# An attention and expert layer on one core: one speed flag per batch, slot table cleared early, tables loaded by head group, tiles one step later, expert rows added last

**Trace summary.** The page is one execution under the profiler, slowest core; times in us unless marked ns, Lnnn a source line. Parts: engine busy times, 40 slices in busy tenths (PEclk is TensorE's granted clock), DMA queues, the critical chain, the costliest instruction groups (busy, mean ns, idle before and its releaser), DMA issues.

```text
span 344.7 us, 13842 instructions
## 1 busy us (share of the span) xinstructions
PE 321.6 (93%) x5579; PEld 168.2 (49%) x5579; DVE 235.8 (68%) x655; ACT 296.6 (86%) x530; POOL 205.2 (60%) x271
## 2 busy tenths in 40 slices
PE   5888899989997999999999999999999999999965
PEld 5557424333332456555555655455555555553323
DVE  7998777686186627993499637993499628991663
ACT  1868798999997989999999988999989989999950
POOL 8446810777773366667666764567645767663740
PEclk9999999999999999999999999999999999999999
DMA  6494899841274555655454734555244626311722
GB/s 173 71 287 121 257 179 226 256 136 49 84 187 98 129 146 153 163 150 141 138 128 137 176 112 125 136 162 132 91 141 105 185 86 155 119 39 52 210 63 61
DMA packets 71596, 47.89 MB, mean 139 GB/s; under 512 B 31238, under 2 KB 65350, under 8 KB 71515
## 3 DMA queue, kind: packets, MB, share of 16 engines
q1 hardware_dynamic: 68347, 41.65, 47.5%
q0 software_dynamic: 2272, 4.69, 4.0%
q10 hardware_dynamic: 912, 0.66, 1.1%
HBM read 35.19 MB, written 11.98 MB: 137 GB/s over the span
## 4 chain that ended last, share of the span: by engine, by line
PE 54%; POOL 12%; DVE 9%; DMA 9%; SPq 6%; issue 5%; ACT 4%; POOLq 0%; ACTq 0%
PE ps L1476 19%; PE ps L1377 19%; PE ps L1410 9%; POOL xslot_dram L681 9%; PE ps L1423 5%; DMA xslot_dram<-free_rows 4%; ACT probs L843 3%; DVE ps L1016 2%; SPq L434 2%; DVE xn_row L904 2%; DMA xslot_dram<-xn_row,slot 2%; DMA xn_cols<-y_dram 1%; SPq L488 1%; POOL x_sb L696 1%; SPq L413 1%
## 5 line engine op out<-in xcount | busy, mean ns | idle before, releaser
L843 ACT ACTIVATE probs<-ps 128x512 f32<-128x512 f32 x384 | 201.1, 617 | 20.8 <-DVE ps L1016 16.0
L1476 PE MATMUL ps<-q_aug,k_aug 128*32 128x512 bf16 x2048 | 153.3, 380 | 4.1 <-ACT probs L843 1.4
L1377 PE MATMUL ps<-probs,v_aug 128*32 128x512 f32 x1024 | 132.4, 593 | 5.0 <-ACT probs L843 4.9
L1476 PEld LDWEIGHTS ps<-q_aug,k_aug 128*32 128x32 bf16 x2048 | 52.5, 96 | 107.3 <-ACT probs L843 60.2
L1016 DVE SCALAR_TENSOR_TENSOR ps<-ps,ndelta,toep 128x256 f32<-128x256 f32 (+2 forms) x160 | 74.2, 513 | 34.2 <-PE ps L1476 32.8
L1016 DVE SCALAR_TENSOR_TENSOR ps<-ps,toep 128x384 f32<-128x384 f32 (+2 forms) x160 | 64.0, 449 | 19.2 <-PE ps L1476 18.5
L847 ACT ACTIVATE probs<-ps 128x1024 f32<-128x1024 f32 x64 | 62.9, 1031 | 6.1 <-PE ps L1476 6.1
L713 POOL TENSOR_TENSOR gated<-gv_sb 128x256 f32<-128x256 f32 x39 | 28.4, 728 | 54.6 <-DVE gv_sb L1152 54.0
L687 POOL DMA_INDIRECT y_dram<-ytok,meta x39 | 39.2, 1005 | 13.8 <-DVE ytok L1163 8.3
L681 POOL DMA_INDIRECT xslot_dram<-xn_row,slot x32 | 31.2, 975 | 26.0 <-DMA xslot_dram<-free_rows 16.0
L1377 PEld LDWEIGHTS ps<-probs,v_aug 128*32 128x32 f32 x1024 | 30.2, 110 | 31.4 <-ACT probs L843 10.0
(11 more groups left out here) (143 smaller groups left out, 220.3 us busy)
## 6 DMA issues: line engine op xcount, KB each, us to landing
w_ring<-in_w_t SPq DMA_DIRECT2D x39, 256.0 KB
w_ring<-in_w_t SPq DMA_DIRECT2D x39, 128.0 KB, 3.4
q_aug<-parts_dram SPq DMA_DIRECT2D x144, 32.0 KB
k_aug<-parts_dram SPq DMA_DIRECT2D x48, 96.0 KB
toep<-ext_dram SPq DMA_DIRECT2D x4, 768.0 KB, 4.1
parts_dram<-room SPq DMA_DIRECT2D x8, 384.0 KB, 3.7
xslot_dram<-free_rows SPq DMA_DIRECT2D x4, 650.0 KB, 13.0
room<-xslot_dram SPq DMA_DIRECT2D x36, 64.0 KB
```

The source lines that it names most:

```text
L843: act.activation(p[:, j2 * CHUNK:(j2 + 1) * CHUNK], ps[:, bank + j2, :], ACT.Exp, scale=QSCALE).then_inc(probs_ready, 1)
L1377: last = mm(ps[32 * h:32 * h + VROW, PV_BANKS[c], :], v_aug[:, b * BLOCKS + j, at:at + VROW], probs[:, (g % 2) * HG + h, j2 * CHUNK:(j2 + ...
L1476: last = mm(ps[strip:strip + 32, score_bank(it, g, h) + j2, :], k_aug[:, h, j * P + strip:j * P + strip + 32], q_aug[:, h, c * CHUNK:(c + ...
```

**Timings so far.**

| what | value |
|---|---|
| median of three runs | 344.78 us (344.24 to 344.88) |
| the profiled execution, its own time | 346.46 us |
| its span in the profile | 344.7 us |
| granted TensorE clock over the span | 1.0 |
| TensorE (PE) busy | 321.6 us, 93% |
| ScalarE (ACT) busy | 296.6 us, 86% |
| VectorE (DVE) busy | 235.8 us, 68% |
| GpSimd (POOL) busy | 205.2 us, 60% |

**Task.**

```python
xn = layernorm(x)
q, k, v = split_heads(xn @ W_qkv + b_qkv)                 # 16 heads, 8 features each
scores = einsum("bihd,bjhd->bhij", q, k) / sqrt(8)
scores += rel_bias[clip(i - j + 128, 0, 256)]             # per head
attn = softmax(scores) @ v
topv, topi = top_k(xn @ Wg.T, 2); w = softmax(topv)
h = silu(xn @ W1.T + b1) * (xn @ W2.T + b2)               # per expert, 256 wide
moe = sum over the two experts of w * (h @ W3.T + b3)
out = x + attn @ W_out + b_out + moe
```

**Patch.** The flag becomes two, one for each batch. The flag of batch 0 is computed from the first half of the tokens, ahead of the projections of the second half being finished; the bounds of batch 1 are reduced in steps 3 and 5, its flag is set in step 11, and the engines branch on it ahead of step 32. The slot table is cleared from three of its four sources while the parts of q and k are still being computed, the fourth a little later. The near tables of the head groups 1, 2 and 3 are loaded one by one instead of together. The values of batch 0 are projected and saved earlier, ScalarE issues the first load of keys from its own queue, and its change to the exponential's table comes earlier. Tiles run in steps 18 to 58 instead of 17 to 57, and the wide steps move with them. GpSimd adds the expert rows behind all steps, and so behind the last normalisation that it does, instead of behind step 60. The general path is split in two in the same way; it is left out below.

```diff
...
-TILE_STEPS = [s for s in range(17, 58) if s not in (37, 45)]
+TILE_STEPS = [s for s in range(18, 59) if s not in (37, 45)]
...
+BOUND_STEPS = {3: [(2, 0)], 5: [(2, 1), (3, 0), (3, 1)]}
+FLAG_STEP = GROUPS + PAIRS - 1
...
-WIDE_STEPS = [7, 8, 9, 10, 12, 13, 14, 15, 16, 60, 61, 62, 63]
+WIDE_STEPS = [7, 8, 9, 10, 12, 13, 14, 15, 16, 17, 61, 62, 63]
...
-        fast_i = sb("fast_i", [1, 1], I32)
+        fast_i = sb("fast_i", [1, BATCH], I32)
...
-        SUM_BANK, WARM_BANKS, LOGIT_BANKS = 4, (3, 7), (7, 5)
-        RANK_BANK, V_BANKS = 5, (5, 6)
+        SUM_BANKS, SUM_COL, WARM_BANKS, LOGIT_BANKS = (2, 6), (0, 2 * P), (3, 4), (7, 5)
+        RANK_BANK, V_BANKS = 5, (2, 3, 5, 6)
         PROJ_BANKS = 6, 6, 4, 5, 6
...
+            def clear_slots(r):
+                sp.dma_start(xslot_dram.rearrange("(a r p) d -> r p a d", r=RING, p=P)[r],
+                             free_rows[:, r:r + 1, :].broadcast_to([P, X_SLOTS // RING, XCOLS])).then_inc(slots_clear, 16)
+            sp.wait_ge(zeros_ready, 1)
+            for r in range(RING - 1):
+                clear_slots(r)
             sp.wait_ge(ext_stored, 32)
...
             store_parts(0)
             sp.wait_ge(far_ready, 2 * PARTS)
             sp.dma_start(far_dram, far).then_inc(far_stored, 16)
-            store_parts(1)
             sp.wait_ge(parts_stored[0], 32)
             sp.wait_ge(shift_stored, 16)
             load_q(0, 0)
-            sp.wait_ge(far_stored, 16)
-            load_k(0, 0)
+            store_parts(1)
+            store_parts(2)
+            clear_slots(RING - 1)
             sp.wait_ge(parts_stored[1], 32)
-            load_k(0, 1)
+            load_k(sp, 0, 1)
             load_q(0, 1)
-            store_parts(2)
             store_parts(3)
             sp.wait_ge(flag_ready, 1)
             fast = sp.value_load(fast_i[0:1, 0:1], min_val=0, max_val=1)
             with sp.If(fast < 1):
...
-            sp.wait_ge(zeros_ready, 1)
-            for r in range(RING):
-                sp.dma_start(xslot_dram.rearrange("(a r p) d -> r p a d", r=RING, p=P)[r],
-                             free_rows[:, r:r + 1, :].broadcast_to([P, X_SLOTS // RING, XCOLS])).then_inc(slots_clear, 16)
-            for hg in range(1, NHG):
-                load_toep(hg * HG, (hg + 1) * HG, ld_toep_rest)
-            sp.wait_ge(b3_stored, 16)
-            sp.wait_ge(b3_clear, 1)
-            sp.dma_start(b3_rows[0:PARTS * EXPERTS, :], b3_dram.rearrange("a e f -> (a e) f")).then_inc(ld_b3, 16)
+            load_toep(HG, 2 * HG, ld_toep_rest[1])
...
+                if s == NHG * GROUPS:
+                    with sp.If(fast_late < 1):
+                        load_general(1)
                 step(s // GROUPS, s % GROUPS)
+                if s == PAIRS + 2:
+                    load_toep(2 * HG, 3 * HG, ld_toep_rest[2])
+                if s == GROUPS:
+                    load_toep(3 * HG, 4 * HG, ld_toep_rest[3])
+                    sp.wait_ge(b3_stored, 16)
+                    sp.wait_ge(b3_clear, 1)
+                    sp.dma_start(b3_rows[0:PARTS * EXPERTS, :], b3_dram.rearrange("a e f -> (a e) f")).then_inc(ld_b3, 16)
+                if s == FLAG_STEP + 2:
+                    sp.wait_ge(flag_ready, BATCH)
+                    fast_late = sp.value_load(fast_i[0:1, 1:2], min_val=0, max_val=1)
...
+            pool.iota(xn_row[:].bitcast(I32)[:, :, D], pattern=[[P, TILES]], base=0, channel_multiplier=1).then_inc(ids_ready, 1)
+            link(pool.memset(free_rows[:], 0.0))
+            pool.iota(free_rows[:].bitcast(I32)[:, :, D], pattern=[[P, RING]], base=TOPK * TOK, channel_multiplier=1).then_inc(zeros_ready, 1)
...
+            split_rest(0)
+            pool.wait_ge(b3_ready, 1)
+            pool.tensor_tensor(b3_r[:], b123_sb[:, GV:BIASES], b3_p[:, 0, :], ALU.subtract).then_inc(b3_ready, 1)
+            split_rest(1)
             pool.wait_ge(ld_bv, 16)
             for n in range(HALVES):
                 add_value_bias(n)
+            split_rest(2)
+            split_rest(3)
...
+                total_general(0)
             pool.memset(b3_rows[:].bitcast(F32), 0.0).then_inc(b3_clear, 1)
             pool.wait_ge(b3_ready, 3)
@@ -736,12 +762,18 @@
                     hidden(m)
             for s in range(ITERS * GROUPS):
+                if s == NHG * GROUPS:
+                    with pool.If(fast_late < 1):
+                        total_general(1)
                 step(s // GROUPS, s % GROUPS)
-                if s == TILE_STEPS[-1] + DRAIN + 1:
-                    for n in Y_ORDER:
-                        pool.wait_ge(xb_ready, n + 1)
-                        add_tiles(n)
+                if s == FLAG_STEP + 2:
+                    pool.wait_ge(flag_ready, BATCH)
+                    fast_late = pool.value_load(fast_i[0:1, 1:2], min_val=0, max_val=1)
+            pool.wait_ge(xb_ready, NCH)
+            for n in Y_ORDER:
+                add_tiles(n)
...
+            def save_v(n):
+                act.wait_ge(v_ready, n + 1)
+                act.activation(v_heads[:, CT * n:CT * (n + 1), :, 0:DK], ps[:, V_BANKS[n], :].rearrange("p (t h d) -> p t h d", h=HEADS, d=DK),
+                               ACT.Copy).then_inc(v_saved, 1)
             act.wait_ge(ld_consts, 16)
             act.wait_ge(ld_bqk, 16)
-            for n in (0, 2):
-                save_xt(n)
-                save_xt(n + 1)
-                if n == 0:
-                    root(1)
+            save_xt(0)
+            save_xt(1)
+            root(1)
+            save_qk(0)
+            save_mid(0)
+            save_qk(1)
+            act.wait_ge(v_clear, 1)
+            for n in range(HALVES):
+                save_v(n)
+            act.wait_ge(ld_b123, 16)
+            act.activation(b3_p[:, 0, :], b123_sb[:, GV:BIASES], ACT.Copy).then_inc(b3_ready, 1)
+            act.wait_ge(rstd_ready, BATCH)
+            act.activation(std0[:], rstd[:], ACT.Exp).then_inc(std_ready, 1)
+            act.activation(before[:], before_f, ACT.Copy).then_inc(before_ready, 1)
+            save_mid(1)
+            save_xt(2)
+            save_xt(3)
+            act.wait_ge(b3_ready, 2)
+            act.activation(b3_p[:, 1, :], b3_r[:], ACT.Copy).then_inc(b3_ready, 1)
+            act.wait_ge(parts_stored[0], 32)
+            act.wait_ge(far_stored, 16)
+            act.wait_ge(ring_clear, 1)
+            load_k(act, 0, 0)
+            for n in (2, 3):
                 save_qk(n)
                 save_mid(n)
-                save_qk(n + 1)
-                save_mid(n + 1)
-            def save_v(n, bank):
-                act.wait_ge(v_ready, n + 1)
-                act.activation(v_heads[:, CT * n:CT * (n + 1), :, 0:DK], ps[:, bank, :].rearrange("p (t h d) -> p t h d", h=HEADS, d=DK),
-                               ACT.Copy).then_inc(v_saved, 1)
-            for n in range(HALVES):
-                save_v(n, n)
-            act.activation(before[:], before_f, ACT.Copy).then_inc(before_ready, 1)
-            act.wait_ge(ld_b123, 16)
-            act.activation(b3_p[:, 0, :], b123_sb[:, GV:BIASES], ACT.Copy).then_inc(b3_ready, 1)
-            act.wait_ge(b3_ready, 2)
-            act.activation(b3_p[:, 1, :], b3_r[:], ACT.Copy).then_inc(b3_ready, 1)
-            act.activation(std0[:], rstd[:], ACT.Exp).then_inc(std_ready, 1)
-            act.wait_ge(split_q, NCH)
-            act.wait_ge(split_k, NCH)
             act.wait_ge(const_stored, 16)
             act.wait_ge(far_stored, 16)
             act.wait_ge(ext_stored, 32)
...
+            def bound(n, side):
+                dve.wait_ge(qk_saved, 2 * n + side + 1)
+                return dve.tensor_reduce(absmax[:, side, n:n + 1], part[:, side, 0, n * CHUNK:(n + 1) * CHUNK], AX, ALU.max, apply_absolute_value=True)
+            def weigh_bound(b):
+                link(dve.tensor_reduce(sq2[:], absmax[:, :, b * HALVES:(b + 1) * HALVES], AX, ALU.max))
+                dve.tensor_tensor(sq2[:], sq2[:], sq2[:], ALU.mult).then_inc(bound_ready, 1)
+            def compare_bound(b):
+                sums = ps[0:HEADS, SUM_BANKS[b], SUM_COL[b]:SUM_COL[b] + 2]
+                dve.wait_ge(sum_ready, b + 1)
+                link(dve.tensor_copy(okc[:, 0:1], sums[:, 0:1]))
+                link(dve.tensor_tensor(okc[:, 2:3], sums[:, 1:2], okc[:, 0:1], ALU.mult))
+                link(dve.tensor_tensor(okc[:, 2:3], okc[:, 2:3], okc[:, 4:5], ALU.is_le))
+                dve.tensor_tensor(okc[:, 5:6], okc[:, 2:3], okc[:, 3:4], ALU.mult).then_inc(ok_ready, 1)
+            def set_flag(b):
+                dve.wait_ge(count_ready, b + 1)
+                dve.tensor_scalar(fast_i[:, b:b + 1], ps[0:1, SUM_BANKS[b], SUM_COL[b] + 8:SUM_COL[b] + 9], HEADS - 0.5, None, ALU.is_ge).then_inc(flag_ready, 1)
             dve.wait_ge(ld_bqk, 16)
-            for n in (0, 2):
-                split(n)
-                if n == 0:
-                    normalise_input(1)
-                else:
-                    largest(0)
-                    places(0)
```

(151 more changed lines are left out.)

142 lines of the change are left out of this document (67 added, 75 removed).

**Predicted.** Between three idle stretches, ScalarE (up to step 17) and TensorE (tile steps) were taken to bound the kernel. Gains of 3.0, 1.6 and 3.5 less 1 and 0.5 gave 6.6 us, so 338.2 us, range 335.5 to 341.8.

**Effect.** Change in run time: +1.4%.

| | before | after |
|---|---|---|
| median | 344.83 us (344.24 to 348.04, 4 runs) | 350.29 us (349.60 to 350.97, 4 runs) |
| ratio to before, 95% interval | | 1.0139 [1.0073, 1.0204] |
| span of the profiled execution | 344.7 us | 348.7 us |
| granted TensorE clock over the span | 1.0 | 0.976 |

A forecast was written before the change was run, and what follows sets the result against it.

The forecast's parts named there:

- The first exponential near 33.7 us: Start of attention: with the flag near 30 us, the first exponential moves from 36.70 to near 33.7, winning 3.0 us.
- the strongest way to the other side: Start: ScalarE stops for stored parts, early clears fill queues, steps start 3 us later, late additions hold last store; 346 us.
- The first tile: Tile steps: table cleared early, scatters end some 8 us sooner, tiles come a step later; TensorE's 1.6 us wait goes.
- The end: Last steps: GpSimd's normalisation goes ahead of the eight expert-row additions; about 3.5 us of ScalarE's 3.89 us idle are won.
- The up to 1 us that late additions might cost: End: expert-row additions finish about as late as the last projection, which may cost up to 1 us.
- The second flag: Ahead of step 32: a second flag and a branch, on a full TensorE, cost about 1 us.
- the 0.5 us for small work moved onto VectorE: Steps 1 to 7: small work moved onto VectorE costs 0.5 us.

**Why the prediction was wrong.**

The prediction was 338.2 us, 6.6 us faster, in a range of 335.5 to 341.8; the kernel took 350.29, against 344.83 before. The main cause is the early clearing of the slot table, which the prediction had counted as a gain. It puts three transfers of 650 KB on SyncE's queue from 10.7 us on, ahead of the near table and of the parts of q and k from which attention starts. SyncE's issue of the near table then took 4.12 us instead of 0.39, the first parts were issued for storing at 21.58 us instead of 17.58, and the first queries were loaded from 30.42 instead of 24.21. The first exponential came at 43.58 instead of 36.70, 6.9 us later; the end of the kernel won 3.4 us back, and that was not enough. Two runs on a second chip show it from both sides. Put into the old kernel alone, the early clears made it slower than the old kernel on the same chip (ratio 1.0112, interval 1.0075 to 1.0149), with the first exponential at 43.78 us. Taken out of the changed kernel alone, they brought its first exponential back to 36.90 us and its ratio to the kernel before to 0.9797 (0.9726 to 0.9867), where the whole change had 1.0139 on the first chip.

The Trainium skill, in "DMA: Bandwidth & Descriptors", section "Queues, rings and completion order", says that SyncE owns one ring on each DMA engine, and that an engine consumes a ring's descriptors in order. The trace agrees: behind the clears the stores of the parts of chunk 0, the first 512 tokens, took up to 8.2 us to land, with 3.7 us as the median of all transfers of parts that the trace times; with the clears late none took more than 4.6.

- **"The first exponential near 33.7 us" (3.0 us won): this step failed.** It was to come from a flag near 30 us, computed from half of the tokens. The prediction knew that the stores and loads of q go through one queue and yet took their times from a trace in which the clears were not on it: what the clears do to that queue stood at nothing in the sum. It was 6.9 us lost. The same event was named as the strongest way to the other side, as a start 3 us later, and all ways to a slower kernel together got a chance of 0.05: the mechanism was seen, its size and its likelihood were not worked out. The trace of the kernel before pointed to it: a clear took 13.0 us to land there, and SyncE had 8.7 us from the near table (15.5) to the first queries (24.2).
- **What was left out of that step: the clock.** The earlier flag leaves TensorE without work between the last projection and the matmul that counts the heads within bounds, and of the three groups of idle matmuls that the kernel before runs around its flag (0.94 us each) the change keeps one, behind that place. With the clears late the wait was only 2.85 us, yet the granted clock was 0.51 for the stretch from 30 to 40 us, the router products took 3.58 us instead of 1.85, and the first exponential stood at 36.90, no sooner than in the kernel before. With eleven idle matmuls in this wait the clock stayed at 1.0 and the first exponential came at 33.79 us. So the 3.0 us sooner start exists (2.9 measured), but needs both corrections. The Trainium skill ("TensorE: Matmul & The Clock Gate", section "Part 1: The HAM clock gate") says that the halved clock is the resting state and that activity releases it; the traces agree, with 0.50 behind the wait and 1.0 where it was filled. The fall is not the main cause. The clock fell both with the clears early and with the clears late, and the first exponential came at 43.58 and at 36.90 us; and with the wait of the changed kernel filled and the clears left early the clock stayed at 1.0 and the ratio was still 1.0081, of which a fill 2 us too long explains 0.006 at most.
- **ScalarE's stop.** The change makes ScalarE wait for the stored parts, to load the first keys, before it saves the projections of the third chunk of tokens, and it stood for 8.08 us. With this load and its wait moved to SyncE, the clears still early, the ratio was 1.0003: TensorE then waited 4.9 us for keys instead. The stop makes late parts dearer, and is not what makes them late.
- **The first tile (1.6 us won, scatters 8 us sooner): the wait went, the reason was half wrong.** From the first exponential to the first tile the kernel with late clears and a filled wait needed 80.8 us; one step of 4.06 us more than the 78.1 before would be 82.2; so about 1.4 us went. In the changed kernel itself it was 82.4 us, with the first of these steps at the half clock, so nothing came back there. And the early clears were not needed for it. With them the scatters began at 66.8 us instead of 59.9, since all of the start, and the slots with it, came later; even without that, only about 2.7 us could have come back, as the slots and weights were ready at 56.2 us before. With the clears late the scatters began at 62.9, behind a wait of 22.6 us for the clears, and still neither TensorE nor ScalarE stood at the first tile. The step by which the tiles moved was enough.
- **The end (3.5 us won): right.** ScalarE's wait ahead of the last eight exponentials fell from 3.89 to 0.47 us, which is 3.42. With the additions put back ahead of the last normalisation it was 8.60 us, and the kernel with late clears lost its gain (ratio 1.0109). The up to 1 us that late additions might cost, named but not in the sum, did not come: the last of them ended at 342.2 of 348.7 us.
- **The second flag (1 us lost): did not show.** From the first to the last tile, a stretch of 40 steps with the new branch in it, the times are 193.1 us before and 192.8 after. Its matmuls stand outside that stretch, in step 11, and were not measured by themselves, nor was the 0.5 us for small work moved onto VectorE.

With both corrections, clears late and the wait filled, the time was 339.67 us against 345.47 on the same chip, 5.8 us less, where the sum had said 6.6. With the clears late alone it was 342.32 against 348.26 on another chip, 5.9 us less, so the times do not show what the filled wait adds. Three transfers in the wrong place in a queue turned this gain into a loss of 5.5 us. The other parts of the change (the near tables loaded one by one, the change to the exponential's table taken earlier) were not undone one by one.

**What to carry to other kernels.**

A transfer that nobody waits for soon is not free when it is issued early: look at what stands behind it on the same queue, and at the start of a kernel put the loads and stores that open the critical path first. Before moving one forward, work out from the trace what it would have to gain: here ScalarE stood 2.3 us at the first tile, at most 2.7 us of the wait for the clears could come back, and each clear took 13 us to land. And where a change takes work from in front of TensorE, look for the wait that it opens, as a short one can cost the clock: here waits of 2.0 to 2.9 us did, for the next 7 to 14 us.

**What the runs showed of the hardware.**

- The issue itself got slow. SyncE spent 0.39 us on handing over the near table (768 KB) before, and 4.12 us behind the three clears (4.65 in the old kernel with early clears), so that later instructions of SyncE were late before their transfers had even begun.
- Waits of TensorE of 2.04, 2.28 and 2.85 us ahead of the same matmul, in three kernels with the new order, were each followed by the half clock. With the wait of 2.85 us (27.6 to 30.4) the granted clock was 1.0 from 29 to 30 us, 0.64 from 30 to 31 and 0.50 from 31 on, and it was back at 1.0 from 41 on, though TensorE was busy without a break from the end of the wait.
- On the way to the flag two VectorE operations on 16 numbers took 0.98 and 1.08 us, where the like took 0.15 before. In the run with late clears and the filled wait they stand at 27.42 and 28.44, while GpSimd ran two of its subtractions from 27.24 to 29.52. It is the same in the other kernels with the new order. The operation just before them, which has one operand in PSUM, took 0.14 us beside the same subtraction. The two cost about 1.8 us on the way to the flag (an estimate: 0.98 and 1.08 less 0.15 each), most of TensorE's wait of 2.85 us. That GpSimd holds them up is only read from the times; no run took it apart.
